# Window attention block: V and the output weights in four turned copies, so that the folded values use all sixteen 32x32 places

## The chip, the cores and the metric

The kernel runs on all 8 cores of one Trainium2 chip; nothing is exchanged between them. The metric is the device time of the slowest core, in microseconds (us). All data are f32. TensorE records an f32 matmul as two passes, each a weight load (PEld) and a matmul (PE); a transpose is one pass.

## What is computed

Cut to what matters (x is 2x128x128x128, NH = 8 heads of dh = 16 channels, windows of WS = 8 by 8 pixels):

```python
pf = conv(x, Wp, stride 8) + bp              # patch features, one per window
pf = gelu(batchnorm(pf))                     # mean, var, gamma, beta
q  = conv1x1(x, Wq, bq)                      # per pixel
k, v = split(conv1x1(pf, Wkv, bkv))          # per window, per head
ku, vu = unfold3(k), unfold3(v)              # each window sees its 3x3 neighbour windows
attn = softmax(einsum('bpqd,bpdk->bpqk', q, ku) * scale)   # 64 pixels x 9 windows
out  = conv1x1(einsum('bpqk,bpdk->bpqd', attn, vu), Wo, bo)
```

## The kernel before

Each core has a quadrant of one image: 8x8 own windows of 64 pixels, with a border row and column of neighbours (9x9 cells = 81). The engines' programs are written out by hand, one queue of instructions for each engine in the order of the code, with semaphores between them; nothing is scheduled by a tool.

Stage one: x and the convolution weights come in by kernel rows; TensorE runs the convolution (L252) and, in between, the queries of all pixels (L234, L244; the last two blocks are `last_queries(0)` and `last_queries(1)`). ScalarE applies batchnorm and gelu (L400) and copies queries to SBUF (L382, L390).

Stage two: K and V are projected from the 81 patch features (L271, L273). VectorE spreads K to one masked copy for each head, `k_heads` (L487 to L496). ScalarE adds V's bias into a padded grid `v_sb` (L407).

Stage three works in 8 steps of 8 windows (`STEPS`), as four pairs of windows that are 128 pixels wide (`PAIRS`, `PIX`). `scores(s)` on TensorE (L290) is 8 matmuls of 64 output rows by 72 columns. VectorE takes maximum, shift, sum, reciprocal (L511, L517, L522, L527), ScalarE the exponential (L416), GpSimd the normalising product into `attn` (L580). `transpose(s)` on TensorE (L323) and a copy on ScalarE (L425) give `attn_t`.

Values and output projection are folded into one: attention rows are 16 window positions (a 4x4 patch of windows, `ab` = 0 or 1 for the two halves of a step) times 8 heads, and the matrix that they are multiplied by, `u_sb`, holds for each such position and head the value times the output weights. GpSimd builds `v_heads`: for each of 16 groups (8 steps, two halves) the 4x4 patch of V, once for each of the two heads in a strip of 32 channels, masked (L564). `output_values(n)` on TensorE (L309) multiplies, strip by strip, 32 channels by 32 positions-and-heads with the 32 rows of the output weights: 32x32 tiles of the array with 128 moving columns, at the four diagonal places, since strip i of the channels gives strip i of the rows of u. One call makes two steps, 16 matmuls, one bank; four calls stand between the first five score blocks. ScalarE copies each bank to `u_sb` (L420). `project(s)` (L345) multiplies `u_sb` by `attn_t`, ScalarE or VectorE adds the bias (L430, L435, L542, L546), and SyncE's queue stores (L209, L213).

PSUM's eight banks are reused: queries in banks 1 and 2, K and V in 3 and 4, u in 4 and 3, transposes in 1 and 2, output in 3 and 4, scores in 5, 6, 0, 7.

Of the kernel before, what the change touches and what calls it, by code (L numbers as in the profile page):

```python
# [22 lines left out]
CONV = OWN + 1  # L23
# [24 lines left out]
STRIP = 32  # L48
STRIPS = C // STRIP
COL_HALVES = [slice(0, C // 2), slice(C // 2, C)]  # L50
Q_LAG = 2
# [6 lines left out]

BP, GAMMA, BETA, MEAN, VAR, BQ, BK, BV, BO = range(9)
N_VECS = 9  # L60
WK, WV, WO, IDENT = range(4)
EARLY = N_VECS + NH + HEADS_EACH + C


def build(nc, x, wp, early, mats, out):
# [5 lines left out]
    with ExitStack() as ctx:  # L71
        def sb(name, shape):
            return ctx.enter_context(nc.sbuf_tensor(name, shape, F32))
# [6 lines left out]
        wp_sb = sb("wp_sb", [C, WS, WS, C])  # L80
        mats_sb = sb("mats_sb", [C, 4, C])
        early_sb = sb("early_sb", [C, EARLY])
# [7 lines left out]

        v_sb = sb("v_sb", [C, C])

        k_heads = sb("k_heads", [C, NH, GRID, GRID])

        v_heads = sb("v_heads", [C, STEPS, 2, HEADS_EACH, 4, 4])

# [9 lines left out]

        u_sb = sb("u_sb", [ROWS, STEPS, 2, C])
        out_sb = sb("out_sb", [C, STEPS, STEP_PIX])
# [6 lines left out]
        score_ps, attn_t_ps, out_ps = [bank[5], bank[6], bank[0], bank[7]], bank[1:3], bank[3:5]  # L115
        u_ps = [bank[4], bank[3]]

# [7 lines left out]
        def block_of(flat, parts, kh, n, width):  # L125
# [7 lines left out]
                     for kh in range(WS)]  # L133
        early_landed = sem("early_landed")
        late_landed = sem("late_landed")
        var_eps_ready = sem("var_eps_ready")
# [52 lines left out]
        def _(sp):  # L189


            for kh in range(WS):
# [25 lines left out]
        def _(pe):  # L218
# [39 lines left out]
            for kh in range(WS):  # L258
# [9 lines left out]

            pe.wait_ge(late_landed, 16)
# [25 lines left out]

            def output_values(n):

                pe.wait_ge(v_heads_ready, 2 * n + 2)
                if n == 1:

                    pe.wait_ge(k_heads_ready, 2)
                if n >= 2:
                    pe.wait_ge(u_kept, n - 1)
                for s in (2 * n, 2 * n + 1):
                    for ab in range(2):
                        col = (s % 2 * 2 + ab) * C
                        for strip in range(STRIPS):
                            rows = slice(strip * STRIP, (strip + 1) * STRIP)
                            mm = nc.tensor.matmul(  # L309
                                u_ps[n % 2][rows, col:col + C],  # L310
                                v_heads[rows, s, ab, :, :, :].rearrange("p h r c -> p (h r c)"),
                                mats_sb[rows, WO, :], start=True, stop=True, skip_group_check=True,
                                tile_position=(strip * STRIP, strip * STRIP))
                mm.then_inc(u_done, 1)

            def transpose(s):

                pe.wait_ge(attn_ready, s + 1)
                if s >= 2:

                    pe.wait_ge(attn_t_kept, s - 1)
                for p in range(PAIRS):
                    tr = nc.tensor.transpose(attn_t_ps[s % 2][:, p * PIX:(p + 1) * PIX],  # L323
                                             attn[:, s, p, :, :, :].rearrange("p h r c -> p (h r c)"),
                                             mats_sb[:, IDENT, :])
                tr.then_inc(attn_t_done, 1)

            def project(s):

                pe.wait_ge(attn_t_kept, s + 1)  # L330
                if s == 0:

                    pe.wait_ge(u_kept, STEPS // 2)
                if 2 <= s <= WHOLE_OUTS + 1:
# [6 lines left out]
                for ab in range(2):  # L341
                    into = out_ps[s % 2][:, ab * cols:(ab + 1) * cols]
                    if s >= WHOLE_OUTS:
                        into = group_out_ps[s - WHOLE_OUTS][ab]
                    mm = nc.tensor.matmul(into, u_sb[:, s, ab, :], attn_t[:, s, :, ab, :],  # L345
                                          start=True, stop=True, skip_group_check=True)
                    if s >= WHOLE_OUTS:
                        mm.then_inc(group_out_done[ab], 1)
# [4 lines left out]

            for n in range(STEPS // 2):
                scores(n)
                output_values(n)
            scores(4)
            transpose(0)
# [9 lines left out]
        def _(act):  # L368
# [26 lines left out]
            for kh in range(Q_ROWS):  # L395
# [9 lines left out]
            act.wait_ge(grids_zeroed, 2)  # L405
            v_grid = v_sb[:, 0:GRID * GRID].rearrange("p (i j) -> p i j", i=GRID)
            nc.scalar.activation(v_grid[:, 1:1 + CONV, 1:1 + CONV],  # L407
                                 v_ps[:, 0:CELLS].rearrange("p (i j) -> p i j", i=CONV),
                                 ACT.Identity, bias=vec(BV)).then_inc(v_ready, 1)

# [6 lines left out]

            def keep_output_values(n):
                act.wait_ge(u_done, n + 1)
                nc.scalar.activation(u_sb[:, 2 * n:2 * n + 2, :, :].rearrange("p s g c -> p (s g c)"),  # L420
                                     u_ps[n % 2][:, :], ACT.Copy).then_inc(u_kept, 1)

# [14 lines left out]

            exponentials(0)
# [111 lines left out]
        def _(pool):  # L550
            nc.gpsimd.memset(k_heads[:, :, :, :], 0.0).then_inc(grids_zeroed, 1)
            nc.gpsimd.memset(v_sb[:, :], 0.0).then_inc(grids_zeroed, 1)
            nc.gpsimd.memset(attn[:, :, :, :, :, :].rearrange("p s m h r c -> p (s m h r c)"), 0.0)\  # L553
# [4 lines left out]
            pool.wait_ge(v_ready, 1)  # L558
            v_grid = v_sb[:, 0:GRID * GRID].rearrange("p (i j) -> p i j", i=GRID)
            for s in range(STEPS):  # L560
                r, c0 = place(s)
                for ab in range(2):
                    c = c0 + 2 * ab
                    mul = nc.gpsimd.tensor_tensor(  # L564
                        v_heads[:, s, ab, :, :, :],
                        v_grid[:, r:r + 4, c:c + 4].unsqueeze(1).broadcast_to([C, HEADS_EACH, 4, 4]),
                        v_mask.unsqueeze(2).unsqueeze(3).broadcast_to([C, HEADS_EACH, 4, 4]), ALU.mult)
                mul.then_inc(v_heads_ready, 1)

# [74 lines left out]
```

## Time and profile before

| | us |
|---|---|
| runs | 58.33, 59.48, 61.19 (median 59.48) |
| profiled execution, its time | 58.53 |
| its span on core 5, the slowest | 56.4 |
| spans of the eight cores | 54.7 to 56.4 |
| TensorE busy (PE) | 46.3 (82%) |
| ScalarE, VectorE, GpSimd busy | 23.6, 16.9, 17.0 |

The span is from a core's first to its last instruction; 2.1 us of the profiled execution's time lie around it. Times in rows count from the span's start. The span has two halves: up to about 30 us TensorE works beside the loads, from there on stages two and three run without any load.

### The profile page before, as it was taken

What the parts mean: (1) busy time and instruction counts of PE and PEld (TensorE: products, weight loads), DVE (VectorE), ACT (ScalarE), POOL (GpSimd) and SP (SyncE); (2) the same over time, 40 slices, a digit from 0 to 9 for tenths busy, and PEclk for the clock granted to TensorE, in tenths of its full rate; (3) what the DMA queues carried; (4) which work ended last, traced back from release to release, by engine and by line L of the source; (5) the groups of instructions that cost most, each with busy time, mean ns of one, the idle gap of its engine ahead of it and who ended that gap; (6) DMA issues with size and microseconds to landing.
All of it is one profiled execution on the core that took longest, in us unless ns stands there. A gap on an engine that the chain in (4) does not pass through costs nothing.

```text
span 56.4 us, 1534 instructions; the slowest of 8 cores (54.7 to 56.4 us)
## 1 busy us (share of the span) xinstructions
PE 46.3 (82%) x641; PEld 34.4 (61%) x641; DVE 16.9 (30%) x51; ACT 23.6 (42%) x43; POOL 17.0 (30%) x55
## 2 busy tenths in 40 slices
PE   4984029899999579869669999999999999999900
PEld 4963027882854456254454569778888788868500
DVE  0000270000000000000000964789459393773330
ACT  0800371000431404040406985545473949957600
POOL 6996000000000000000000698357707816590000
PEclk9999965555999999999999999999999999999999
DMA  0597999899999999997100000000000043556573
GB/s 0 99 273 178 230 263 296 304 303 297 306 312 332 328 328 344 276 317 282 36 17 0 0 12 0 0 12 0 0 0 12 0 186 126 190 190 232 189 253 126
DMA packets 5334, 9.38 MB, mean 166 GB/s; under 512 B 592, under 2 KB 1616, under 8 KB 5328
## 3 DMA queue, kind: packets, MB, share of 16 engines
q1 hardware_dynamic: 5040, 9.01, 51.1%
q10 hardware_dynamic: 288, 0.27, 1.9%
q8 instruction: 5, 0.08, 0.6%
q14 instruction: 1, 0.01, 0.1%
HBM read 7.19 MB, written 2.10 MB: 165 GB/s over the span
## 4 chain that ended last, share of the span: by engine, by line
PE 41%; SPq 24%; DMA 24%; issue 2%; POOL 2%; DVE 1%; ACT 1%; POOLq 0%
DMA wp_sb<-wp_in 24%; SPq L198 15%; PE bank L345 13%; PE bank L290 9%; SPq L194 9%; PE bank L309 7%; PE bank L323 7%; POOL v_heads L564 2%; PE bank L244 2%; PE bank L252 1%; DVE out_sb L546 1%; PE bank L271 1%; ACT v_sb L407 1%; PE bank L273 0%; POOLq L558 0%
## 5 line engine op out<-in xcount | busy, mean ns | idle before, releaser
L252 PEld LDWEIGHTS bank<-x_sb,wp_sb 128*64 128x64 f32 x256 | 11.9, 155 | 12.8 <-issue 6.7
L252 PE MATMUL bank<-x_sb,wp_sb 128*64 128x81 f32 x256 | 13.7, 259 | 6.4 <-DMA wp_sb<-wp_in 6.2
L564 POOL TENSOR_TENSOR v_heads<-v_sb,early_sb 128x32 f32<-128x32 f32 x16 | 3.6, 257 | 26.5 <-ACT v_sb L407 26.5
L580 POOL TENSOR_TENSOR attn<-exps,recips 128x72 f32<-128x72 f32 x32 | 8.9, 308 | 6.9 <-DVE recips L527 6.9
L382 ACT ACTIVATE q_sb<-bank,early_sb 128x512 f32<-128x512 f32 x6 | 4.1, 688 | 14.9 <-PE bank L234 14.9
L345 PE MATMUL bank<-attn_t,u_sb 128*128 128x256 f32 x32 | 8.4, 389 | 0.0
L487 DVE SCALAR_TENSOR_TENSOR k_heads<-bank,early_sb 128x72 f32<-128x72 f32 x3 | 0.7, 287 | 22.6 <-PE bank L271 22.6
L234 PE MATMUL bank<-x_sb,early_sb 128*64 128x512 f32 x24 | 7.0, 667 | 0.0
L290 PE MATMUL bank<-k_heads,q_sb 128*64 128x72 f32 x128 | 6.5, 245 | 0.0
L290 PEld LDWEIGHTS bank<-k_heads,q_sb 128*64 128x64 f32 x128 | 5.4, 138 | 1.9 <-issue 1.3
L345 PEld LDWEIGHTS bank<-attn_t,u_sb 128*128 128x128 f32 x32 | 5.4, 190 | 0.8 <-ACT attn_t L425 0.2
L425 ACT ACTIVATE attn_t<-bank 128x512 f32<-128x512 f32 x8 | 4.8, 600 | 2.0 <-PE bank L323 2.0
L323 PE MATMUL bank<-mats_sb,attn 128*128 128x128 f32 x32 | 5.0, 278 | 0.0
L522 DVE TENSOR_REDUCE sums<-exps 128x32 f32<-128x288 f32 x8 | 3.6, 449 | 3.3 <-ACT exps L416 3.3
L416 ACT ACTIVATE exps<-shifted 128x288 f32<-128x288 f32 x8 | 3.5, 443 | 2.3 <-DVE shifted L517 2.3
L309 PE MATMUL bank<-mats_sb,v_heads 32*32 32x128 f32 x128 | 4.3, 271 | 0.1
L323 PEld LDWEIGHTS bank<-mats_sb,attn 128*128 128x128 f32 x32 | 3.7, 140 | 1.1 <-POOL attn L580 0.4
L511 DVE TENSOR_REDUCE maxes<-bank 128x32 f32<-128x288 f32 x8 | 3.5, 435 | 2.2 <-PE bank L290 2.2
L222 PE MATMUL bank<-const-bfloat16-1.0 128*32 128x128 bf16 x29 | 3.2, 309 | 0.8 <-PEq L628 0.8
L517 DVE TENSOR_TENSOR shifted<-bank,maxes 128x288 f32<-128x288 f32 x8 | 3.6, 449 | 0.0
L309 PEld LDWEIGHTS bank<-mats_sb,v_heads 32*32 32x32 f32 x128 | 3.2, 104 | 0.6 <-POOL v_heads L564 0.3
L553 POOL MEMSET attn<- 128x4096 f32 x1 | 3.5, 3515 | 0.0
(41 smaller groups left out, 30.3 us busy)
## 6 DMA issues: line engine op xcount, KB each, us to landing
wp_sb<-wp_in SPq DMA_DIRECT2D x13, 256.0 KB, 9.7
x_sb<-x_in SPq DMA_DIRECT2D x7, 324.0 KB, 9.8
out<-out_sb SPq DMA_DIRECT2D x7, 256.0 KB, 2.1
x_sb<-x_in SPq DMA_DIRECT2D x2, 162.0 KB, 4.2
wp_sb<-wp_in SPq DMA_DIRECT2D x1, 320.0 KB, 6.4
wp_sb<-wp_in SPq DMA_DIRECT2D x2, 128.0 KB, 13.2
mats_sb<-mats_in SPq DMA_DIRECT2D x1, 256.0 KB, 12.9
out<-out_sb SPq DMA_DIRECT2D x2, 128.0 KB, 2.0
```

The costliest lines, as they stand in the source:

```text
L194: sp.dma_start(x_sb[:, kh, a:b, :].rearrange("c w n -> c (w n)"), block_of(x, x_parts, kh, n, CELLS)).then_inc(x_landed[kh][n], 16)
L198: sp.dma_start(wp_sb[:, kh, a:b, :].rearrange("c w n -> c (w n)"), block_of(wp, wp_parts, kh, n, C)).then_inc(wp_landed[kh][n], 16)
L234: mm = nc.tensor.matmul(q_ps[kh % 2][cols, :], wq_sb[:, cols], own_pixels(kh)[:, :, 0:OWN, 0:OWN], start=True, stop=True)
L252: mm = nc.tensor.matmul(conv_ps[cols, 0:CELLS], wp_sb[:, kh, kw, cols], x_sb[:, kh, kw, :], start=(kh + kw == 0), stop=(kh + kw == 2 * (WS ...
L290: mm = nc.tensor.matmul(score_ps[s % SCORE_BANKS][ab * TAPS:(ab + 1) * TAPS, p * SCORES:(p + 1) * SCORES], q_sb[:, r, c, :], k_heads[:, :, ...
L309: mm = nc.tensor.matmul(u_ps[n % 2][rows, col:col + C], v_heads[rows, s, ab, :, :, :].rearrange("p h r c -> p (h r c)"), mats_sb[rows, WO, ...
L323: tr = nc.tensor.transpose(attn_t_ps[s % 2][:, p * PIX:(p + 1) * PIX], attn[:, s, p, :, :, :].rearrange("p h r c -> p (h r c)"), mats_sb[: ...
L345: mm = nc.tensor.matmul(into, u_sb[:, s, ab, :], attn_t[:, s, :, ab, :], start=True, stop=True, skip_group_check=True)
L382: nc.scalar.activation(q_sb[:, :, :, kh * WS:(kh + 1) * WS].rearrange("p i j w -> p (i j) w"), q_ps[kh % 2][:, :].rearrange("p (w n) -> p ...
L425: nc.scalar.activation(attn_t[:, s, :, :, :].rearrange("p m g t -> p (m g t)"), attn_t_ps[s % 2][:, :], ACT.Copy).then_inc(attn_t_kept, 1)
L564: mul = nc.gpsimd.tensor_tensor(v_heads[:, s, ab, :, :, :], v_grid[:, r:r + 4, c:c + 4].unsqueeze(1).broadcast_to([C, HEADS_EACH, 4, 4]), ...
L580: mul = nc.gpsimd.tensor_tensor(attn[:, s, p, :, r:r + 3, c:c + 3], e.rearrange("p (h r c) -> p h r c", h=NH, r=3), over_window, ALU.mult)
```

## The change

The array's places are (row strip, column strip): the row strip is where weights and moving data lie in SBUF, the column strip where the result goes in PSUM. For strip i of channels to reach column strip i from another row strip, V and the output weights must lie there: so both exist in four turns, turned by 0, 32, 64 and 96 partitions. The host sends the output weights and V's bias four times (`mats` 7 matrices instead of 4, in another order, in two DMAs; three more columns in `early`). The V projection is done by 16 matmuls with 32 output rows each, four turns side by side in one bank, and ScalarE adds the bias in four ACTs. Group g of `v_heads` is read from turn g % 4. `output_values()` is one call after five score blocks: 64 matmuls, in which 16 in a row have 16 different places and the turns go to banks 1 to 4. ScalarE copies the four banks, the last two only after the copy of the first transposes; the first two transposes wait for the copies of the banks that they reuse, 1 and 2. The exponentials 0 to 2 stand ahead of the copies. u's layout in `u_sb` follows the turns.

```diff
-            sp.dma_start(mats_sb[:, :, :], mats).then_inc(late_landed, 16)
+            sp.dma_start(mats_sb[:, 0:IDENT, :], mats[:, 0:IDENT]).then_inc(kv_mats_landed, 16)
+            sp.dma_start(mats_sb[:, IDENT:, :], mats[:, IDENT:]).then_inc(late_landed, 16)
...
-            nc.tensor.matmul(v_ps[:, 0:CELLS], mats_sb[:, WV, :], pf_sb[:, :], start=True, stop=True)\
-                .then_inc(kv_done, 1)
+            for turn in range(TURNS):
+                for strip in range(STRIPS):
+                    row = (strip + turn) % STRIPS * STRIP
+                    mm = nc.tensor.matmul(v_ps[row:row + STRIP, turn * CELLS:(turn + 1) * CELLS],
+                                          mats_sb[:, WV, strip * STRIP:(strip + 1) * STRIP], pf_sb[:, :],
+                                          start=True, stop=True, skip_group_check=True,
+                                          tile_position=(0, row))
+            mm.then_inc(kv_done, 1)
...
+            def output_values():
 
-                    pe.wait_ge(k_heads_ready, 2)
...
+                pe.wait_ge(late_landed, 16)
+                pe.wait_ge(q_kept, Q_ROWS + 2)
+                pe.wait_ge(k_heads_ready, 2)
+                for n in range(GROUPS // TURNS):
+                    pe.wait_ge(v_heads_ready, (n + 1) * TURNS)
+                    for turn in range(TURNS):
                         for strip in range(STRIPS):
-                            rows = slice(strip * STRIP, (strip + 1) * STRIP)
+                            row = (strip + turn) % STRIPS * STRIP
+                            rows, cols = slice(row, row + STRIP), slice(strip * STRIP, (strip + 1) * STRIP)
                             mm = nc.tensor.matmul(
-                                u_ps[n % 2][rows, col:col + C],
-                                v_heads[rows, s, ab, :, :, :].rearrange("p h r c -> p (h r c)"),
-                                mats_sb[rows, WO, :], start=True, stop=True, skip_group_check=True,
-                                tile_position=(strip * STRIP, strip * STRIP))
+                                u_ps[turn][cols, n * C:(n + 1) * C],
+                                v_heads[rows, n * TURNS + turn, :, :, :].rearrange("p h r c -> p (h r c)"),
+                                mats_sb[rows, WO + turn, :], start=True, stop=True, skip_group_check=True,
+                                tile_position=(row, strip * STRIP))
                 mm.then_inc(u_done, 1)
...
                 pe.wait_ge(attn_ready, s + 1)
-                if s >= 2:
+                if s < 2:
+
+                    pe.wait_ge(u_kept, s + 1)
+                else:
...
+            for turn in range(TURNS):
+                last = nc.scalar.activation(
+                    v_sb[:, turn, 1:1 + CONV, 1:1 + CONV],
+                    v_ps[:, turn * CELLS:(turn + 1) * CELLS].rearrange("p (i j) -> p i j", i=CONV),
+                    ACT.Identity, bias=vec(BV + turn))
+            last.then_inc(v_ready, 1)
...
+            def keep_output_values(turn):
+                act.wait_ge(u_done, 1)
+                nc.scalar.activation(u_sb[:, turn, :, :].rearrange("p n c -> p (n c)"),
+                                     u_ps[turn][:, :], ACT.Copy).then_inc(u_kept, 1)
...
-            v_grid = v_sb[:, 0:GRID * GRID].rearrange("p (i j) -> p i j", i=GRID)
-            for s in range(STEPS):
-                r, c0 = place(s)
-                for ab in range(2):
-                    c = c0 + 2 * ab
...
+            for g in range(GROUPS):
+                r, c = place(g // 2)
+                c += 2 * (g % 2)
+                nc.gpsimd.tensor_tensor(
+                    v_heads[:, g, :, :, :],
+                    v_sb[:, g % TURNS, r:r + 4, c:c + 4].unsqueeze(1).broadcast_to([C, HEADS_EACH, 4, 4]),
+                    v_mask.unsqueeze(2).unsqueeze(3).broadcast_to([C, HEADS_EACH, 4, 4]), ALU.mult)\
+                    .then_inc(v_heads_ready, 1)
...
+            for s in range(3):
+                exponentials(s)
             keep_output_values(0)
-            exponentials(1)
             keep_output_values(1)
-            exponentials(2)
-            keep_output_values(2)
-            keep_output_values(3)
             for s in range(STEPS):
                 keep_attn_t(s)
+                if s == 0:
+                    keep_output_values(2)
+                    keep_output_values(3)
```

TensorE's order of before around the folded values, from the second score block on; a row is a run of matmuls, with the bank that they write:

```order
L290 MATMUL bank6<-k_heads,q_sb 64x72 [waits q_kept,k_heads_ready]
L290 MATMUL bank6<-k_heads,q_sb 64x72 x7
L309 MATMUL bank3<-mats_sb,v_heads 32x128 [waits k_heads_ready,v_heads_ready]
L309 MATMUL bank3<-mats_sb,v_heads 32x128 x15
L290 MATMUL bank0<-k_heads,q_sb 64x72 [waits q_kept,k_heads_ready]
L290 MATMUL bank0<-k_heads,q_sb 64x72 x7
L309 MATMUL bank4<-mats_sb,v_heads 32x128 [waits u_kept,v_heads_ready]
```

TensorE's order after the change, from the fifth score block to the first transposes (the order's rows of the second and third quarter of the block are left out):

```order
L301 MATMUL bank5<-k_heads,q_sb 64x72 [waits shifted_ready,q_kept,k_heads_ready]
L301 MATMUL bank5<-k_heads,q_sb 64x72 x7
L318 MATMUL bank1<-mats_sb,v_heads 32x128 [waits k_heads_ready,v_heads_ready,q_kept,late_landed]
L318 MATMUL bank1<-mats_sb,v_heads 32x128 x3
L318 MATMUL bank2<-mats_sb,v_heads 32x128 x4
L318 MATMUL bank3<-mats_sb,v_heads 32x128 x4
L318 MATMUL bank4<-mats_sb,v_heads 32x128 x4
L318 MATMUL bank1<-mats_sb,v_heads 32x128 [waits v_heads_ready]
...
L335 MATMUL bank1<-mats_sb,attn 128x128 [waits u_kept,attn_ready]
```

The value matmuls no longer alternate with scores and wait for banks to be copied; instead the first transposes wait for `u_kept`.

ScalarE's order of before, from V's bias to the first copy of transposes:

```order
L407 ACTIVATE v_sb<-bank4,early_sb 128x9x9 [waits grids_zeroed,kv_done]
L411 ACT_TABLE_LOAD
L411 ACTIVATE bn<-bn 128x1
L390 ACTIVATE q_sb<-bank2,early_sb 128x32x16 [waits q_done]
L416 ACTIVATE exps<-shifted 128x288 [waits shifted_ready]
L420 ACTIVATE u_sb<-bank4 128x512 [waits u_done]
L416 ACTIVATE exps<-shifted 128x288 [waits shifted_ready]
L420 ACTIVATE u_sb<-bank3 128x512 [waits u_done]
```

The same place after the change:

```order
L418 ACTIVATE v_sb<-bank4,early_sb 128x9x9 [waits grids_zeroed,kv_done]
L418 ACTIVATE v_sb<-bank4,early_sb 128x9x9 x3
L424 ACT_TABLE_LOAD
L424 ACTIVATE bn<-bn 128x1
L401 ACTIVATE q_sb<-bank2,early_sb 128x32x16 [waits q_done]
L429 ACTIVATE exps<-shifted 128x288 [waits shifted_ready] x3
L433 ACTIVATE u_sb<-bank1 128x512 [waits u_done]
L433 ACTIVATE u_sb<-bank2 128x512 [waits u_done]
L438 ACTIVATE attn_t<-bank1 128x512 [waits attn_t_done]
L433 ACTIVATE u_sb<-bank3 128x512 [waits u_done]
L433 ACTIVATE u_sb<-bank4 128x512 [waits u_done]
L429 ACTIVATE exps<-shifted 128x288 [waits shifted_ready]
```

Three exponentials now stand ahead of the first copy of u, and the fourth exponential behind the last one.

## Rows read from the trace of the kernel before

**Rows 1.** The page's chain that ended last, shares of the span by line

```profile
DMA wp_sb<-wp_in 24%; SPq L198 15%; PE bank L345 13%; PE bank L290 9%; SPq L194 9%; PE bank L309 7%; PE bank L323 7%; POOL v_heads L564 2%; PE bank L244 2%; PE bank L252 1%; DVE out_sb L546 1%; PE bank L271 1%; ACT v_sb L407 1%; PE bank L273 0%; POOLq L558 0%
```

**Rows 2.** Timeline of core 5, TensorE's matmuls: start us, busy us, what

```profile
27.03 0.79 PE L252 MATMUL bank<-x_sb,wp_sb 128*64 128x81 f32 x16
...
30.65 0.39 PE L273 MATMUL bank<-pf_sb,mats_sb 128*128 128x81 f32 x2
30.97 1.10 PE L244 MATMUL bank<-x_sb,early_sb 128*64 128x512 f32 x4
31.90 0.77 PE L290 MATMUL bank<-k_heads,q_sb 128*64 128x72 f32 x16
...
33.81 0.83 PE L290 MATMUL bank<-k_heads,q_sb 128*64 128x72 f32 x16
34.56 1.08 PE L309 MATMUL bank<-mats_sb,v_heads 32*32 32x128 f32 x32
...
38.09 1.08 PE L309 MATMUL bank<-mats_sb,v_heads 32*32 32x128 f32 x32
...
39.84 0.66 PE L323 MATMUL bank<-mats_sb,attn 128*128 128x128 f32 x4
...
42.52 0.48 PE L345 MATMUL bank<-attn_t,u_sb 128*128 128x256 f32 x1
```

**Rows 3.** Groups by line, 32.7 to 39.9 us: busy us, mean ns of one

```profile
L309 PE MATMUL bank<-mats_sb,v_heads 32*32 32x128 f32 x128 | 4.3, 271 | 0.1
L290 PE MATMUL bank<-k_heads,q_sb 128*64 128x72 f32 x64 | 3.3, 246 | 0.0
```

**Rows 4.** Stretch, length, busy us of PE, PEld, DVE, ACT, POOL; clock

```profile
8.10:8.20 0.10, 0.04 (x2) 0.07 (x3) 0.09 (x1) 0.00 (x0) 0.00 (x0) 0.50 0.27 102
...
42.00:45.00 3.00, 3.00 (x41) 2.49 (x38) 2.22 (x7) 2.12 (x5) 2.12 (x8) 1.00 0.03 5
```

**Rows 5.** The same of L309 alone: PE, then PEld; (x) counts records under way

```profile
34.79:34.83 0.04, 0.04 (x12) 0.04 (x8) 1.00 0.00 0
34.83:34.90 0.07, 0.07 (x12) 0.07 (x4) 1.00 0.00 0
34.90:34.94 0.04, 0.04 (x12) 0.04 (x8) 1.00 0.00 0
```

**Rows 6.** Timeline of ScalarE, 31 to 40 us

```profile
31.07 0.33 ACT L407 ACTIVATE v_sb<-bank,early_sb 128x81 f32<-128x81 f32 x1
...
32.82 0.67 ACT L390 ACTIVATE q_sb<-bank,early_sb 128x512 f32<-128x512 f32 x1
33.70 0.44 ACT L416 ACTIVATE exps<-shifted 128x288 f32<-128x288 f32 x1 [0.21 <-DVE shifted L517]
34.05 0.58 ACT L420 ACTIVATE u_sb<-bank 128x512 f32<-128x512 f32 x1
...
39.23 0.60 ACT L420 ACTIVATE u_sb<-bank 128x512 f32<-128x512 f32 x1 [0.64 <-PE bank L309]
```

**Rows 7.** Timelines of GpSimd and VectorE

```profile
31.55 3.56 POOL L564 TENSOR_TENSOR v_heads<-v_sb,early_sb 128x32 f32<-128x32 f32 x16 [26.45 <-ACT v_sb L407]
...
41.86 0.45 DVE L517 TENSOR_TENSOR shifted<-bank,maxes 128x288 f32<-128x288 f32 x1
...
43.20 0.45 DVE L517 TENSOR_TENSOR shifted<-bank,maxes 128x288 f32<-128x288 f32 x1
```

**Rows 8.** Timeline of weight loads, windows ending at 8.16, 8.17, 27.03, 27.04

```profile
8.13 0.18 PEld L252 LDWEIGHTS bank<-x_sb,wp_sb 128*64 128x64 f32 x1 [3.18 <-issue]
8.13 0.22 PEld L252 LDWEIGHTS bank<-x_sb,wp_sb 128*64 128x64 f32 x2 [3.18 <-issue]
...
27.00 0.13 PEld L252 LDWEIGHTS bank<-x_sb,wp_sb 128*64 128x64 f32 x1 [0.99 <-DMA x_sb<-x_in]
27.00 0.17 PEld L252 LDWEIGHTS bank<-x_sb,wp_sb 128*64 128x64 f32 x2 [0.99 <-DMA x_sb<-x_in]
```

**Rows 9.** The page's 40 slices of 1.41 us: DMA rate

```profile
GB/s 0 99 273 178 230 263 296 304 303 297 306 312 332 328 328 344 276 317 282 36 17 0 0 12 0 0 12 0 0 0 12 0 186 126 190 190 232 189 253 126
```

More of the change, by code:

```diff
@@ L49 @@
 STRIPS = C // STRIP
+TURNS = STRIPS
+GROUPS = 2 * STEPS
 COL_HALVES = [slice(0, C // 2), slice(C // 2, C)]
@@ L57 @@
 BANK = 512
-BP, GAMMA, BETA, MEAN, VAR, BQ, BK, BV, BO = range(9)
-N_VECS = 9
-WK, WV, WO, IDENT = range(4)
+BP, GAMMA, BETA, MEAN, VAR, BQ, BK, BO, BV = range(9)
+N_VECS = BV + TURNS
+WK, WV, IDENT, WO = range(4)
+N_MATS = WO + TURNS
 EARLY = N_VECS + NH + HEADS_EACH + C
@@ L89, in build @@
         k_sb = sb("k_sb", [C, CELLS - EARLY_ROWS * CONV])
-        v_sb = sb("v_sb", [C, C])
+        v_sb = sb("v_sb", [C, TURNS, GRID, GRID])
         k_heads = sb("k_heads", [C, NH, GRID, GRID])
-        v_heads = sb("v_heads", [C, STEPS, 2, HEADS_EACH, 4, 4])
+        v_heads = sb("v_heads", [C, GROUPS, HEADS_EACH, 4, 4])
         q_sb = sb("q_sb", [C, OWN, OWN, TAPS])
@@ L115, in build @@
         score_ps, attn_t_ps, out_ps = [bank[5], bank[6], bank[0], bank[7]], bank[1:3], bank[3:5]
-        u_ps = [bank[4], bank[3]]
+        u_ps = bank[1:5]
         group_out_ps = [[b[:, 0:PAIRS * TAPS] for b in banks] for banks in
@@ L134, in build @@
         early_landed = sem("early_landed")
+        kv_mats_landed = sem("kv_mats_landed")
         late_landed = sem("late_landed")
@@ L266, in _ @@
             last_queries(0)
-            pe.wait_ge(late_landed, 16)
+            pe.wait_ge(kv_mats_landed, 16)
             pe.wait_ge(pf_ready, 1)
@@ L331, in project @@
                 if s == 0:
-                    pe.wait_ge(u_kept, STEPS // 2)
+                    pe.wait_ge(u_kept, TURNS)
                 if 2 <= s <= WHOLE_OUTS + 1:
@@ L344, in project @@
                         into = group_out_ps[s - WHOLE_OUTS][ab]
-                    mm = nc.tensor.matmul(into, u_sb[:, s, ab, :], attn_t[:, s, :, ab, :],
+                    mm = nc.tensor.matmul(into, u_sb[:, 2 * (s % 2) + ab, s // 2, :], attn_t[:, s, :, ab, :],
                                           start=True, stop=True, skip_group_check=True)
@@ L350, in project @@
                     mm.then_inc(out_done, 1)
[L354 to L357, printed above, removed]
+            for s in range(5):
+                scores(s)
+            output_values()
             transpose(0)
@@ L551, in _ @@
             nc.gpsimd.memset(k_heads[:, :, :, :], 0.0).then_inc(grids_zeroed, 1)
-            nc.gpsimd.memset(v_sb[:, :], 0.0).then_inc(grids_zeroed, 1)
+            nc.gpsimd.memset(v_sb[:, :, :, :], 0.0).then_inc(grids_zeroed, 1)
             nc.gpsimd.memset(attn[:, :, :, :, :, :].rearrange("p s m h r c -> p (s m h r c)"), 0.0)\
@@ L558, in _ @@
             pool.wait_ge(v_ready, 1)
-            v_grid = v_sb[:, 0:GRID * GRID].rearrange("p (i j) -> p i j", i=GRID)
-            for s in range(STEPS):
-                r, c0 = place(s)
-                for ab in range(2):
-                    c = c0 + 2 * ab
[L564 to L568, printed above, removed]
+            for g in range(GROUPS):
[6 more added lines that the diff above has]
+                    .then_inc(v_heads_ready, 1)
             def normalise(s):
@@ L606 @@
     one_head = np.arange(C)[:, None] // DH == np.arange(NH)[None, :]
-    vecs = np.stack([bp, gamma, beta, mean, var, bq, bk, bv, bo], axis=1)
+    turned = [np.roll(np.arange(C), turn * STRIP) for turn in range(TURNS)]
+    vecs = np.stack([bp, gamma, beta, mean, var, bq, bk, bo, *(bv[t] for t in turned)], axis=1)
     of_pair = one_head.reshape(C, STRIPS, HEADS_EACH).any(axis=1)
@@ L610 @@
              np.where(of_pair, np.float32(1), np.float32(0))]
-    mats = [kv[:, 0].reshape(C, C).T, kv[:, 1].reshape(C, C).T, wo.T, np.eye(C, dtype=np.float32)]
+    mats = [kv[:, 0].reshape(C, C).T, kv[:, 1].reshape(C, C).T, np.eye(C, dtype=np.float32),
+            *(wo.T[t] for t in turned)]
     shared = {
```

19 lines of the change are left out of this document (2 added, 17 removed).

## Prediction

> **What bounds the kernel now.** I read the page's chain first, then TensorE's row of the timeline, then the other engines beside it. The chain ends in TensorE's own work for the whole second half: DMA and SyncE's queue carry it up to the last filter block, and after that nearly only PE lines bear weight in it, L290 (scores) 9%, L309 (folded values) 7%, L323 (transposes) 7%, L345 (projections) 13%; `v_heads` on POOL has 2%, `v_sb` on ACT 1% [rows 1]. The timeline says the same: from the value projection at 30.65 to the first transpose at 39.84 one block follows the other, and from there TensorE is busy 3.00 of 3.00 us [rows 2, 4]. So whatever brings the first transpose forward brings the end forward by as much, provided that the softmax chain on ACT, DVE and POOL keeps up. I call that transpose T0; the sum is made for its start. The profiled execution took 58.53 us.
>
> **1. The value projection grows.** Before, it is two passes (an f32 matmul is two records) from 30.65, 0.11 from first to last start, and the next queries start at 30.97. After it, 16 matmuls are 32 passes of 81 columns in eight rounds of four column strips. The nearest row is a convolution part: 16 passes of 81 columns, two at a time, 0.79, which with a last record of about 0.24 is 0.55 from first to last start for its eight pairs [rows 2, 3]. If four strips run at once as two halves do, the projection takes that; if only two do, twice that. The value blocks' four places do start together [rows 5], so I take 0.55. It also changes the array's tile shape, which costs about 0.09 more than going on in the same one: queries at 30.97 come 0.2 after the last value pass. Added: 0.55 - 0.11 + 0.09 = 0.53 (up to 1.1). The first scores move from 31.90 to 32.43; nothing covers it, since TensorE came to them straight from the queries.
>
> **2. ScalarE gets four small copies for one.** L407 takes 0.33 and starts 0.48 later, at 31.55. Two ACTs in a row overlap by 0.09 (0.44 at 33.70, the next at 34.05), so three more cost 0.24 each, 0.33 at most: 0.72 (to 1.0). Everything behind them in ScalarE's queue moves by 1.20: the last query copy ends at 34.69 instead of 33.49, and the first exponential, which now has 0.2 of slack, moves from 33.70 to about 34.60 [rows 6]. POOL's 16 products (3.56) start at 32.74 instead of 31.55 and end at 36.30 [rows 7].
>
> **3. Five score blocks in a row.** Without the change of shape a block takes some 0.59 (0.83 less the last record's 0.246) from its start to the next one's, against 0.75 now (33.81 to 34.56) [rows 2, 3]. Five from 32.43: the fifth starts at 34.79. It waits for the last query copy and the first shift, over at 34.69 plus a tenth, so that wait is hidden with nothing to spare. Its last pass starts at 35.36. The change to 32x32 tiles (0.15) puts the first folded-value pass at 35.5.
>
> **4. The folded values: 64 matmuls, the term that decides.** Now each quarter (16 matmuls, 32 passes) goes in rounds of four, a round in 0.11: from 34.79 to 34.83 four weight loads begin beside four in flight, in the next 0.07 none, then four again [rows 5]. The four diagonal places are full and twelve are idle. With sixteen the array alone would need a quarter, some 0.9 for all 64. What then limits is how fast matmuls are handed to the array. The trace shows that only where the queue has run empty: after the wait at 27.00 the second weight load (of the other column half) begins 0.03 to 0.045 after the first, and after the one at 8.13, where the granted clock is half, just as far [rows 4, 8]. Since it doesn't follow the array's clock, I read it as the hand-over of one f32 matmul: 0.036, for 64 of them 2.30 (1.9 to 2.9). It starts ahead of the block, as soon as the fifth scores are handed over: 34.77 + 8 x 0.036 + 0.05 for an extra wait = 35.1. The last pass starts at 37.45; the `v_heads` of the last quarter (36.30) are there before it is reached.
>
> By the Trainium skill ("TensorE: Matmul & The Clock Gate", Part 3, Measured speedup vs the span model) each further tile adds about 4 ns to one matmul's time; the trace agrees for four, which start inside 0.04 [rows 5]. With that alone the block would be over in about 1 us.
>
> **5. Evacuation and T0.** ScalarE's copy of a filled bank starts 0.34 after the last pass does: the last quarter, 38.09 + 1.08 - 0.27 = 38.90, the copy 39.23 [rows 2, 3, 6]. So the first copy starts at 37.79 and takes 0.60, and T0, which now waits for it because bank 1 is reused, starts at 38.44. The other end of that wait: ScalarE has exponentials 1 and 2 ahead of the copy. One round of exponential, sum and shift is 1.34 (shifts at 41.86 and 43.20 [rows 7]); exponential 0 at 34.60 gives 35.94 and 37.28, and a copy from 37.63: 0.16 to spare. `attn` 0 needs POOL for about 1.1 after 36.30, so 37.4.
>
> **The sum.** Now from the first scores to T0: 39.84 - 31.90 = 7.94. After: 2.93 (scores) + 0.15 (shape) + 1.94 (block) + 0.34 + 0.60 (evacuation) + 0.05 = 6.01. So -1.93, and with the +0.53 of step 1: **-1.40**, T0 at 38.44. A good 0.9 of that block's gain is given back: TensorE stands idle while the first bank is copied, where scores used to cover the copies. From T0 the order on TensorE is the old one. The two copies put behind `attn_t` 0 end at 40.7, ahead of the first projection (42.52 now [rows 2], 41.1 then), and exponential 3, now behind them at about 40.6, feeds a transpose that comes only after that projection. So all later work shifts by 1.40.
>
> Costed at nothing: the matrices arrive as 128 and 320 KB instead of 256. The first is needed no earlier than now; 192 KB more at 276 to 317 GB/s [rows 9] is 0.7 us on a transfer that was used before 30.65 and is needed at 35.5. Without that slack each late tenth would be a tenth. The larger `v_sb` memset runs in POOL's early idle time, and the one more DMA issue stands behind all other loads.
>
> **Rivals.**
> A, the forecast: the hand-over limits, -1.40, own range -0.8 to -1.6. For it: the step that doesn't change with the clock. Against: nothing in the trace runs at that pace for long.
> B, no such limit: the block ends soon after the last `v_heads` (36.3), and the exponentials ahead of the copy on ScalarE decide: T0 at 38.2, -1.6.
> C, the twelve other places bring nothing, because places in one row of the array share what feeds it: four quarters of eight rounds of 0.11, 3.5, last start 38.9, T0 at 39.9: +0.05. For it, in part: two halves that stream different data, the scores, need 0.59 for eight pairs of 72 columns, where the convolution's equal streams need 0.55 for 81 [rows 2, 3]. The Trainium skill (same page, Wait — 56ns, not 53.3ns?) has matmul starts never closer than about 25 ns; the trace agrees on the mean (32 passes in 0.87) and not within a round. By it the 128 passes take 3.2 and T0 moves by -0.25.
> D, slower: going from one set of four places to the next drains the array as a change of shape does. Each of 15 turn changes then costs 0.2 in place of 0.11, 1.35 over C: +1.4, 59.9 for the profiled run. It decides from 0.08 a change upwards. The trace has no such change; against it, the column halves of one shape alternate freely.
>
> **How the numbers follow.** A 0.50, B 0.12, C 0.28, D 0.10. About 2% (1.17 us) is what a measurement here can tell from no change. A is beyond it three times in four (0.37), with B 0.49 faster; D gives 0.10 slower; the rest, 0.41, same. The profiled run would be 57.13. The runs shown are 58.33, 59.48 and 61.19, the profiled one near the lowest; 1.40 off the median gives 58.08. Which of the two levels the next runs have I can't tell, so I take the middle, 57.6. Range: from B off the lowest run, 58.33 - 1.6 = 56.7, to C on the median and a little, 59.6; D stays outside.
>
> **What the profile after would show.** Step 1: 32 value passes within 0.55 to 0.6 and queries 0.5 later. Step 2: four ACTs 0.24 apart. Step 3: five score blocks with no gap, 2.9 long. Step 4: 1.9 to 2.1 from first to last start of the 128 passes; rounds of four 0.11 apart would be C, longer ones D, all within 1.2 B. Step 5: TensorE idle for 0.9 ahead of T0, put down to ACT's u copy. It would be wrong if the exponentials or the query copy come later than here, if the strips of the value projection run one by one, or if the transposes wait for `attn` from T0 on.

## The result and the profile after

The changed kernel takes 56.56 us (median of 4 runs, 56.16 to 57.23) against 58.96 for the one before (median of 4, 58.33 to 61.19): a ratio of 0.9685, 95% interval 0.9610 to 0.9761. The ratio leaves runs out in which a die ran at a lower clock than the other. The profiled execution took 56.16 us, where the one of before took 58.53.

Part of these 2.37 us is luck of the loads. A core's second half begins when TensorE starts the key projection, called K below. On the eight cores of before K starts between 28.67 and 30.36 us, and the slowest core was the one at 30.36; after, K starts between 27.98 and 29.44, with medians 29.13 and 29.02. From K to the last projection all eight cores agree within 0.03 us in both profiles, so everything below is counted from K. Median of the cores, us after K, read from the traces (the block is that of the folded values, T0 the first transpose, P0 the first projection):

| | before | after | forecast |
|---|---|---|---|
| first scores | 1.53 | 2.01 | 2.07 |
| block, first pass | 2.44 (first of four) | 5.17 | 5.15 |
| block, last pass starts | 8.53 | 6.80 | 7.09 |
| exponential 0 | 3.33 | 4.21 | 4.24 |
| exponential 2 | 7.29 | 6.85 | 6.92 |
| first copy of u | 3.68 | 7.20 | 7.43 |
| T0 | 9.48 | 7.92 | 8.08 |
| P0 | 12.15 | 10.57 | 10.76 |
| last projection starts | 22.82 | 21.24 | 21.42 |

So the change itself is worth 1.56 to 1.58 us, the same at T0 as at the last projection. That is 2.7% of 58.5. What follows the last projection, the last output and its store, varies from core to core: 3.22 to 3.68 us before, 3.33 to 3.87 after. So the end of a core's span moves a little less, from K + 26.19 to K + 24.76 at the median, about 1.4 us. No run tries why that tail is as long as it is.

The page's chain of after, shares by line, answers to [rows 1]:

```profile
DMA wp_sb<-wp_in 23%; PE bank L357 14%; SPq L202 12%; SPq L198 8%; PE bank L335 8%; PE bank L257 5%; PE bank L301 4%; ACT L424 2%; ACT v_sb L418 2%; PE bank L249 2%; PE bank L239 2%; DVE sums L535 2%; ACT exps L429 1%; PE bank L281 1%; DVE shifted L530 1%
```

L318, the folded values, is gone from it, and a good part of the scores too (L301 has 4%, L290 had 9%). In their place stand ScalarE's table load and V copies and VectorE's sums. TensorE's row of the timeline (start us, busy us), core 1 of after, where K is 29.36, answers to [rows 2]:

```profile
29.36 0.45 PE L276 MATMUL bank<-pf_sb,mats_sb 128*128 128x81 f32 x2
29.74 0.77 PE L281 MATMUL bank<-pf_sb,mats_sb 128*32 128x81 f32 x32
30.44 1.10 PE L249 MATMUL bank<-x_sb,early_sb 128*64 128x512 f32 x4
31.37 3.23 PE L301 MATMUL bank<-k_heads,q_sb 128*64 128x72 f32 x80
34.53 1.90 PE L318 MATMUL bank<-mats_sb,v_heads 32*32 32x128 f32 x128
37.30 0.63 PE L335 MATMUL bank<-mats_sb,attn 128*128 128x128 f32 x4 [0.87 <-ACT u_sb L433]
37.86 0.83 PE L301 MATMUL bank<-k_heads,q_sb 128*64 128x72 f32 x16
```

Five score blocks run without a gap, then 128 passes in 1.90 us (1.63 from first to last start), where four blocks of 32 used to take 1.08 each. Then TensorE stands idle for 0.87 us, for ScalarE's first copy. ScalarE's row, with [rows 6]:

```profile
30.60 0.99 ACT L418 ACTIVATE v_sb<-bank,early_sb 128x81 f32<-128x81 f32 x4 [0.44 <-PE bank L281]
31.61 1.28 ACT L424 ACT_TABLE_LOAD   x1
...
33.01 0.67 ACT L401 ACTIVATE q_sb<-bank,early_sb 128x512 f32<-128x512 f32 x1
33.58 0.43 ACT L429 ACTIVATE exps<-shifted 128x288 f32<-128x288 f32 x1
34.90 0.45 ACT L429 ACTIVATE exps<-shifted 128x288 f32<-128x288 f32 x1 [0.88 <-DVE shifted L530]
36.23 0.44 ACT L429 ACTIVATE exps<-shifted 128x288 f32<-128x288 f32 x1 [0.89 <-DVE shifted L530]
36.58 1.07 ACT L433 ACTIVATE u_sb<-bank 128x512 f32<-128x512 f32 x2
```

ScalarE has no idle time ahead of the u copies at 36.58: they follow exponential 2. The block's last pass starts at 34.53 + 1.63 = 36.16, and by the 0.34 that the evacuation needs [rows 2, 3, 6] the copy could have begun at 36.50. Two chains end there within 0.08 us of each other by this sum; e3 below measures 0.09.

### The profile page after: what moved, and what is told of

The parts are those of the page before. It is cut to its first block, busy times and chain, and to the rows that moved or that the text cites. A ratio compares the mean times of both kernels' runs of the same rounds, so it can differ in the third digit from the quotient of the medians.

```text
span 53.8 us, 1599 instructions; the slowest of 8 cores (53.1 to 54.1 us)
## 1 busy us (share of the span) xinstructions
PE 43.7 (81%) x671; PEld 33.0 (61%) x671; DVE 16.5 (31%) x51; ACT 24.1 (45%) x46; POOL 16.9 (31%) x55
## 4 chain that ended last, share of the span: by engine, by line
PE 36%; DMA 23%; SPq 19%; ACT 8%; DVE 5%; issue 3%
DMA wp_sb<-wp_in 23%; PE bank L357 14%; SPq L202 12%; SPq L198 8%; PE bank L335 8%; PE bank L257 5%; PE bank L301 4%; ACT L424 2%; ACT v_sb L418 2%; PE bank L249 2%; PE bank L239 2%; DVE sums L535 2%; ACT exps L429 1%; PE bank L281 1%; DVE shifted L530 1%
## 5 line engine op out<-in xcount | busy, mean ns | idle before, releaser
L301 PEld LDWEIGHTS bank<-k_heads,q_sb 128*64 128x64 f32 x128 | 5.2, 138 | 1.1 <-issue 0.8
L301 PE MATMUL bank<-k_heads,q_sb 128*64 128x72 f32 x128 | 5.7, 242 | 0.0
L227 PEld LDWEIGHTS bank<-const-bfloat16-1.0 128*32 128x32 bf16 x29 | 3.0, 143 | 0.7 <-issue 0.7
L443 ACT ACTIVATE out_sb<-bank,early_sb 128x512 f32<-128x512 f32 x4 | 2.8, 692 | 0.7 <-PE bank L357 0.7
```

The lines of the kernel that those rows point to most:

```text
L227: nc.tensor.matmul(warm_ps[0:32, 0:C], ones[:, 0:32], ones, start=True, stop=True)
L301: mm = nc.tensor.matmul(score_ps[s % SCORE_BANKS][ab * TAPS:(ab + 1) * TAPS, p * SCORES:(p + 1) * SCORES], q_sb[:, r, c, :], k_heads[:, :, ...
```

## The experiments

All take the changed kernel as their base, e5 with the edit of e2 and e6 with that of e4. Line numbers are those of each kernel. Us after K, medians of the cores:

| | block | T0 | P0 | last projection |
|---|---|---|---|---|
| after | 5.17 to 6.80 | 7.92 | 10.57 | 21.24 |
| e1_diagonal | 5.17 to 8.60 | 9.67 | 12.32 | 23.00 |
| e2_one_wait | 5.72 to 7.34 | 8.39 | 11.04 | 21.71 |
| e5_half_columns | 5.72 to 6.97 | 7.75 | 10.40 | 21.07 |
| e4_scores_first | 5.17 to 6.80 | 7.93 | 10.31 | 20.95 |
| e6_share_copies | 5.17 to 6.80 | 7.93 | 9.73 | 20.40 |
| e3_copies_first | 5.17 to 6.80 | 7.85 | 10.50 | 21.17 |
| e8_same_places_in_a_row | 5.72 to 8.18 | 9.25 | 11.89 | 22.57 |
| e9_rotated | 5.17 to 6.80 | 7.93 | 10.58 | 21.25 |

Two cores stand apart from these medians: core 7 of e3 is 0.7 us late from the first scores on and core 1 of e9 0.16 us. Both run the key projection at a granted clock below 1.00. On the first of them, whose K is at 32.18, it is 0.50 from 32.18 to 33.20, the lower of the two levels; TensorE had stood idle for 2.28 us there, waiting for filter weights, up to 29.18.

**e1_diagonal: are the places the gain?**

```diff
-                            row = (strip + turn) % STRIPS * STRIP
+                            row = strip * STRIP
...
-                                mats_sb[rows, WO + turn, :], start=True, stop=True, skip_group_check=True,
+                                mats_sb[rows, WO, :], start=True, stop=True, skip_group_check=True,
...
-                    v_sb[:, g % TURNS, r:r + 4, c:c + 4]
+                    v_sb[:, 0, r:r + 4, c:c + 4]
```

> The changed kernel with one thing undone: the 64 matmuls of the folded values all use the four diagonal places again (V and output weights of turn 0). Everything else of the change stays: one block behind five scores, four V copies, five exponentials and copies in the new order. Times are counted from the start of the key projection K, which takes out the loads. Theory 1 (the sixteen places shorten the block): the block goes from 1.63 to about 3.5 us from first to last start, T0 from K + 7.92 to about K + 9.7, the last projection as much later, and the kernel is level with the one before or 0.2 us slower. Rival (the gain comes from putting the matmuls in one block, with fewer changes of tile shape and no waits for banks): the block stays under 2.3 us and most of the 1.57 us are kept.

TensorE's row of its timeline, core 4 (K at 31.09):

```profile
36.26 3.70 PE L318 MATMUL bank<-mats_sb,v_heads 32*32 32x128 f32 x128
40.77 0.63 PE L335 MATMUL bank<-mats_sb,attn 128*128 128x128 f32 x4 [0.81 <-POOL attn L591]
```

The block is 3.43 us from first to last start instead of 1.63, T0 comes 1.75 later, 0.19 after the T0 of before. The timed run of it that counts took 58.49 us, the five of before on its chip 58.45 at the median: level, as far as one run tells. (The row puts TensorE's wait down to GpSimd's product; the product that T0 needs was there at K + 6.95, and the copy of bank 1 signalled at K + 9.54, so it was the copy.) The one block without the sixteen places gains 0.28 from the first scores to T0 (7.67 instead of 7.94), and the larger V projection, which brings the first scores 0.47 later, costs more than that. The rival falls.

**e2_one_wait and e5_half_columns: what limits the block now?**

```diff
+                pe.wait_ge(v_heads_ready, GROUPS)
                 for n in range(GROUPS // TURNS):
-                    pe.wait_ge(v_heads_ready, (n + 1) * TURNS)
```

> The changed kernel, but the block of folded values waits once for all 16 v_heads products instead of before each quarter. Theory 1 (matmuls are handed over at 0.0167 us each, and each first matmul of a quarter, which carries a wait, costs about 0.15 us more): the block starts at K + 5.6 instead of K + 5.17, when the last product is there, and is 1.0 to 1.2 us long instead of 1.63; T0 within 0.1 of K + 7.92. Rival (places in one row of the array share their stream, the waits cost nothing): it stays 1.6 us long and T0 comes 0.4 later.

e5 adds to that the following; its copies to `u_sb` are half as wide too, and GpSimd clears `u_sb` early on:

```diff
-                                u_ps[turn][cols, n * C:(n + 1) * C],
+                                u_ps[turn][cols, n * C:n * C + C // 2],
...
-                                mats_sb[rows, WO + turn, :], start=True, stop=True, skip_group_check=True,
+                                mats_sb[rows, WO + turn, 0:C // 2], start=True, stop=True, skip_group_check=True,
```

> As e2_one_wait, and each of the 64 matmuls streams 64 columns of the output weights instead of 128; the other half of the folded values is left out (zeros), so half of the output's work is missing. Same number of matmuls. Theory 1 (hand-over limits): the steady part of the block keeps its pace, the block shrinks by less than 0.15 us against e2. Rival (the array's streams limit): it shrinks to nearly half.

The block in e2 (core 3), then in e5 (core 7):

```profile
36.10 1.89 PE L318 MATMUL bank<-mats_sb,v_heads 32*32 32x128 f32 x128 [0.47 <-POOL v_heads L575]
```

```profile
35.72 1.47 PE L318 MATMUL bank<-mats_sb,v_heads 32*32 32x64 f32 x128 [0.48 <-POOL v_heads L577]
```

In e2 the length stays 1.62 and T0 comes 0.47 later: the waits cost nothing, and that part of my new theory falls. In e5, with half the columns, the block takes 1.25: neither unchanged nor halved. The single starts show both limits at work. Starts of passes in ns from the block's first, computed from the trace's records, at the end of the first 16 matmuls and behind them:

```
after  (128 columns): 227 233 | 318 427 | 436 452 469 486 502 519 536 552 567 569
e2     (128 columns): 239 245 | 291 400 | 409 442 459 475 492 509 525 540 542 559
e5      (64 columns): 186 193 | 239 294 | 303 336 353 369 381 386 403 414 419 431
```

The first 16 matmuls, which I take to have been waiting in the queue, start their passes 6 or 7 ns apart in the changed kernel, with a pause of 33 ns between their 16 first and their 16 second passes. After that new matmuls come 16 to 17 ns apart (436, 452, 469; from 567 on, second passes of earlier ones stand in between), with 64 columns as with 128. Since it doesn't follow the columns, I call it the pace of the hand-over; what sets it no run shows. And at the head of each later round one matmul runs both passes before the next may start, 109 ns apart with 128 columns, which is the length of one stream. With 64 columns it is 55 at the first head, so that follows the columns; at the other two the next matmul starts after about 44.

How long is a round? It is easy to take it for 16 matmuls, as the code's quarters are, and e2's and e9's expectations do. The weight loads say otherwise. On core 1 of after the loads that wait for `v_heads`, which open the second, third and fourth quarter (matmuls 17, 33 and 49), start at 135, 682 and 1099 ns, and the matmuls that run alone start at 318, 752 and 1185, with loads at 722 and 1157 for the last two. Counted by the loads these are matmuls 17, 34 and 51: one in 17. A round of 17 is 0.434 us: about 0.12 for that first matmul, 15 x 0.0167 = 0.25 from the second to the seventeenth, and 0.066 to the next round.

**e8_same_places_in_a_row and e9_rotated: does the order of places matter?** e8 exchanges the loops, e9 rotates the turns:

```diff
-                for n in range(GROUPS // TURNS):
-                    pe.wait_ge(v_heads_ready, (n + 1) * TURNS)
-                    for turn in range(TURNS):
+                pe.wait_ge(v_heads_ready, GROUPS)
+                for turn in range(TURNS):
+                    for n in range(GROUPS // TURNS):
```

> The changed kernel with the two loops of the block exchanged: all four quarters of turn 0 first, then turn 1 and so on, so that 16 matmuls in a row use the same four places; one wait for all v_heads. Theory 1 (only matmuls close behind one another in the queue run side by side, places further back can't help): the block is as long as on the diagonal, 3.3 to 3.5 us. Rival (the array takes matmuls for free places out of order): it stays under 2.2 us.

```diff
-                    for turn in range(TURNS):
+                    for turn in [(first + n) % TURNS for first in range(TURNS)]:
```

> The changed kernel with the turns in a rotated order in each quarter (0123, 1230, 2301, 3012), so that a place comes again after 12 matmuls for most places instead of always after 16. In the changed kernel and in e2 the first matmul of each round of 16 runs both passes before the next one starts, a stall of about 0.17 us. Theory 1 (that stall hangs on the place coming round again while its last pass runs): it moves or grows, 1.6 to 2.0 us for the block, with irregular stalls. Rival (it comes every 16 matmuls whatever their places): the same 1.63 us with stalls at 16, 32 and 48.

The block of e8, core 0:

```profile
36.74 2.73 PE L318 MATMUL bank<-mats_sb,v_heads 32*32 32x128 f32 x128 [0.48 <-POOL v_heads L575]
```

e8 takes 2.46, between both forecasts. By its starts the first quarter goes at the diagonal's pace, 109 ns a round of four, while passes of the next turn start in the middle of it: places further back in the queue help, but only those within reach. So the order is worth 0.84 us (2.46 against 1.62). e9 takes 1.63, with the stalls at the same points as after (318, 752, 1186 ns; after: 318, 752, 1185). The places of the matmuls that stall differ between the two, so the stall doesn't hang on the place; e2 has it without any wait; and as it comes at every 17th matmul, it follows neither the quarters nor the sets of sixteen places. What counts to 17 there I can't say; it stays open.

**e3_copies_first: which of the two chains decides at T0?**

```diff
-            for s in range(3):
-                exponentials(s)
+            exponentials(0)
+            exponentials(1)
             keep_output_values(0)
             keep_output_values(1)
+            exponentials(2)
```

> The changed kernel with the first two copies of folded values ahead of exponential 2 instead of behind it. Theory 1 (exponential 2, at K + 6.85, and the end of the block, last start at K + 6.80, release the first copy at nearly the same moment): the copy starts 0.06 to 0.1 earlier, at K + 7.1, T0 at K + 7.83 to 7.87, the end the same or 0.1 earlier. Rival (the block alone decides): no difference at all. Rival 2 (the exponential alone decides): 0.3 earlier.

ScalarE in e3, core 7 (K at 32.18; the copy at K + 7.82, 0.71 behind the other cores, as said above):

```profile
40.00 1.09 ACT L433 ACTIVATE u_sb<-bank 128x512 f32<-128x512 f32 x2 [1.13 <-PE bank L318]
40.97 0.45 ACT L429 ACTIVATE exps<-shifted 128x288 f32<-128x288 f32 x1
```

The copy now waits for the block, starts at K + 7.11 instead of 7.20, and T0 moves from 7.92 to 7.85: 0.07, as expected. Exponential 2 was the last to end by 0.09, the block was next; a block that is shorter still would gain nothing in the changed kernel. The signals say the same: the block's end is signalled at K + 7.08 in the changed kernel and the copy starts 0.117 later; in e1, e2, e3 and e8, where it waits for that signal, it starts 0.023 later. e5 is no test of this: its block is signalled at 7.20 and its copy starts at 7.22, so there the block decides, by a hair, and T0 is earlier because its copies are of half the width.

**e4_scores_first and e6_share_copies: what the idle time is worth.**

```diff
-            transpose(0)
             scores(5)
+            transpose(0)
```

> The changed kernel with the sixth score block ahead of the first transposes instead of behind them, so that it fills TensorE's 0.87 us of idle time. Theory 1 (that idle time is on the chain, ScalarE's copies come next): T0 stays at K + 7.9, the second transposes come 0.6 us earlier, the first projection 0.3 to 0.6 earlier, limited by the copies of banks 3 and 4, and the end 0.3 to 0.6 us earlier. Rival (the softmax chain sets the pace from here on): the transposes wait for attn and less than 0.2 us is left at the end.

TensorE, then ScalarE in e4, core 2 (K at 30.03):

```profile
37.03 0.83 PE L301 MATMUL bank<-k_heads,q_sb 128*64 128x72 f32 x16
37.95 1.11 PE L335 MATMUL bank<-mats_sb,attn 128*128 128x128 f32 x8
38.99 0.83 PE L301 MATMUL bank<-k_heads,q_sb 128*64 128x72 f32 x16
40.34 1.10 PE L357 MATMUL bank<-attn_t,u_sb 128*128 128x256 f32 x4 [0.51 <-ACT u_sb L433]
```

```profile
37.23 1.06 ACT L433 ACTIVATE u_sb<-bank 128x512 f32<-128x512 f32 x2
38.62 0.60 ACT L438 ACTIVATE attn_t<-bank 128x512 f32<-128x512 f32 x1 [0.32 <-PE bank L335]
39.11 1.08 ACT L433 ACTIVATE u_sb<-bank 128x512 f32<-128x512 f32 x2
```

The scores fill the gap, T0 stays, and the last projection comes 0.29 earlier; the rest of the 0.6 has moved to P0, which now waits 0.51 for the copies of banks 3 and 4 (39.11 + 1.08 = 40.19). The ratio to the kernel before is 0.9593 (0.9541 to 0.9645), from two runs of e4; beside the changed kernel's 0.9685 (0.9610 to 0.9761) that does not show a gain by itself. e6 takes one of these copies off ScalarE's queue and puts the other ahead of `attn_t`:

```diff
             keep_output_values(1)
+            keep_output_values(2)
             for s in range(STEPS):
                 keep_attn_t(s)
-                if s == 0:
-                    keep_output_values(2)
-                    keep_output_values(3)
...
                 if s >= 1:
                     invert(s - 1)
+                if s == 3:
+                    dve.wait_ge(u_done, 1)
+                    nc.vector.tensor_scalar(u_sb[:, 3, :, :].rearrange("p n c -> p (n c)"), u_ps[3][:, :],
+                                            1.0, None, ALU.mult).then_inc(u_kept_by_dve, 1)
```

> e4_scores_first, and the fourth copy of folded values goes from ScalarE to VectorE (behind the reciprocal of step 2), the third on ScalarE ahead of the first attn_t copy. Theory 1 (after e4 the first projection, at K + 10.31, waits only for ScalarE's copies of u): it moves to K + 9.7 to 9.8, where the seventh score block ends, and the end moves 0.5 us further, to a last projection near K + 20.4; about 2.4 us faster than the kernel before. Rival (the softmax chain is next): VectorE's copy delays the maximum and the sum of steps 3 and 4 by 0.6 us, transposes wait for attn, and nothing or less than 0.2 us is gained over e4.

VectorE, then TensorE in e6, core 4 (K at 29.71):

```profile
37.78 0.34 DVE L540 RECIPROCAL recips<-sums 128x32 f32<-128x32 f32 x1
38.04 0.63 DVE L553 TENSOR_SCALAR u_sb<-bank 128x512 f32<-128x512 f32 x1
38.58 0.44 DVE L524 TENSOR_REDUCE maxes<-bank 128x32 f32<-128x288 f32 x1
```

```profile
38.69 0.82 PE L302 MATMUL bank<-k_heads,q_sb 128*64 128x72 f32 x16
39.44 1.13 PE L359 MATMUL bank<-attn_t,u_sb 128*128 128x256 f32 x4
```

P0 follows the seventh scores without a wait, at K + 9.73, and the last projection starts at 20.40: 0.84 less than after, 2.42 less than before, as theory 1 had it. The timed ratio is 0.9657 (0.9555 to 0.9758) to runs of before on its own chip. The loads of that chip spread more than the half microsecond between e4 and e6, so that gain is shown by the traces from K on and not by these times. And the traces show it at the last projection. At the end of the spans less is left: K + 24.76 after, 24.52 in e4, 24.32 in e6 (medians), because the tail behind the last projection grew from 3.51 to 3.56 and 3.91. In e6 all cores have K within 0.72 us of each other, nearer than in the other two; whether their last stores get in each other's way was not tried.

## Why the prediction was right, and where it was not

The forecast was faster, by 1.40 us; from K to the last projection the change brought 1.57, within the 0.8 to 1.6 given for A (about 1.4 to the end of the span). By the ratio, on the 59.48 that the forecast started from, the changed kernel takes 57.6 (0.9685 x 59.48). Its own median, 56.56, lies 1.0 lower and 0.14 below the stated range of 56.7 to 59.6: 0.17 of that is the change's, the rest the level of the runs, which the range had taken from two runs of before alone. The medians moved by 2.4, more than the change is worth from K on; in the profiled runs 1.0 of the difference is the loads of the slowest core (K at 29.36 after, 30.36 before).

- **The bound** was read rightly: T0 moved by 1.56 and the last projection by 1.58. From T0 to the last projection everything kept its order and its distances.
- **Step 1**, value projection: 0.53 from first to last start (0.55 forecast); first scores 0.48 later (0.53). Four column strips run at once.
- **Step 2**, ScalarE: four copies in 0.99 (1.05), exponential 0 0.88 later (0.90). GpSimd's products took 3.20 instead of 3.56.
- **Step 3**: from the first scores to the block 3.16, forecast 2.93 + 0.15 = 3.08.
- **Step 4** failed in its size and in its evidence. I read the 0.036 us between the first two weight loads after an empty queue [rows 8] as the hand-over of one matmul and made 1.94 of it. The block took 1.63, and the pace within a round is 0.0167 for a matmul. The trace of before already spoke against the reading, in the row beside the one that I read. TensorE's matmuls after the same wait, in windows ending at 27.032 and 27.04:

```profile
27.03 0.26 PE L252 MATMUL bank<-x_sb,wp_sb 128*64 128x81 f32 x1
27.03 0.29 PE L252 MATMUL bank<-x_sb,wp_sb 128*64 128x81 f32 x2
```

In single starts: first load 26.999, its matmul 27.029, second load 27.034, its matmul 27.036. So the second load comes right behind the first matmul, and the two matmuls are 0.007 apart. It is the same at 8.13, at half the granted clock (8.129, 8.160, 8.165, 8.167), and in e2, whose block begins after a wait. Its weight loads, in windows ending at 36.10, 36.112 and 36.117:

```profile
36.07 0.10 PEld L318 LDWEIGHTS bank<-mats_sb,v_heads 32*32 32x32 f32 x1 [0.61 <-issue]
36.07 0.14 PEld L318 LDWEIGHTS bank<-mats_sb,v_heads 32*32 32x32 f32 x3 [0.61 <-issue]
36.07 0.14 PEld L318 LDWEIGHTS bank<-mats_sb,v_heads 32*32 32x32 f32 x4 [0.61 <-issue]
```

The second weight load starts 0.032 after the first, 0.001 behind the first matmul (36.104), the third and the fourth 0.004 and 0.010 after the second. It is a price of starting up, from the first load to its matmul, paid once. That it does not follow the array's clock was right; that it repeats for each matmul was not in the rows.

- **Step 5**: the copy began at K + 7.20, forecast 7.43. Since the block was shorter than forecast, the other end of that wait decided, exponential 2 plus its own time, which I had at 7.27. That is rival B's limit: its T0 was 38.2 on the old scale, K + 7.84; measured 7.92. So the block is limited much as A has it, by a pace that doesn't follow the columns (and a stall per 17 matmuls), but by less than forecast, and what decides T0 is B's mechanism, the exponentials: the first copy could have begun 0.09 earlier but for them (e3). That the -1.40 came within 0.17 is luck in part: the price per matmul that it was made of was wrong and no longer decides, and the other end of the wait lay only 0.16 us short of it in the forecast.
- **C and D** fell: in the steady rounds eight to nine places stream at once on the mean (34 passes of 0.109 in 0.434), and no pause stands at the turn changes. The Trainium skill's floor of about 25 ns between starts ("TensorE: Matmul & The Clock Gate", Wait — 56ns, not 53.3ns?) does not hold for these f32 passes on different places: the trace has 6 or 7 ns in the first round and, over the whole block, 1.63 / 127 = 12.8 ns a pass. The Trainium skill's picture of tiles about 4 ns apart (same page, Part 3, Measured speedup vs the span model) comes near here, with those 6 or 7 ns, for the first 16 matmuls.
- **Costed at nothing**: two transfers instead of one, the larger memset, one more DMA issue. K's median moved by 0.11, less than it varies from core to core. It was not tried by itself.
- The idle time ahead of T0 was forecast as 0.9 and was 0.87. Moving work into it brought the last projection 0.84 earlier (e6), but only after the copies were shared out, since the wait first moved to P0; 0.44 of it is left at the end of the span.

## What to carry to other kernels

A matmul that uses one of four row strips and one of four column strips leaves twelve places idle; keeping its operands in turned copies, made by an earlier projection at the price of 0.47 us, more than halved this block (3.43 to 1.63 us), and successive matmuls have to name different places for it (2.46 where 16 in a row share four). Put a block that frees PSUM by copies where other work covers the copies, or give that work to the gap: here 0.87 us were given back, and one block moved, one copy put ahead and one handed to VectorE brought the last projection 0.84 earlier. Don't read a pace from the first two instructions after an empty queue, and read the matmuls beside the weight loads.

## What the runs showed of the hardware

- In the changed kernel the passes of the first 16 f32 matmuls on sixteen places start 6 or 7 ns apart, with one pause of 33 ns; behind them a new matmul comes every 16 to 17 ns, with 64 columns (e5) as with 128.
- Every 17th matmul of such a stream (the 17th, 34th and 51st) runs its two passes alone, 109 ns apart at 128 columns, without a wait there (e2) and whatever place it names (e9). At 64 columns (e5) it is 55 at the first of them, and the next matmul comes after 44 at the other two.
- The same 64 matmuls take 1.62 us from first to last start over sixteen places in turn (e2), 2.46 with 16 in a row on the same four (e8) and 3.43 on the diagonal alone (e1).
- After a wait on an empty queue the first matmul starts 0.030 to 0.031 us behind its weight load, at full and at half clock, and the second weight load right behind it, 0.032 to 0.036 after the first; in e2 the next loads follow 0.004 and 0.006 apart.
- A change of the array's tile shape takes 0.16 to 0.21 us from the last start of the old shape to the first of the new.
